# Six Strassen jobs instead of four, the mixing one job earlier, the down product three chunks behind

**Profile.** How to read it: one execution, slowest core, us unless ns; L and a number is a source line. 1 busy time by engine, 2 the same in 40 slices (tenths; PEclk the granted TensorE clock), 3 DMA queues, 4 the chain that set the end, 5 groups by cost and what they waited for, 6 DMA issues and landing times.

```text
span 534.7 us, 8324 instructions
## 1 busy us (share of the span) xinstructions
PE 519.4 (97%) x3150; PEld 312.8 (58%) x3150; DVE 392.6 (73%) x701; ACT 261.2 (49%) x457; POOL 185.0 (35%) x193
## 2 busy tenths in 40 slices
PE   7989989999999999999999999999989899999997
PEld 5434456556565655656565565656555455666586
DVE  8757775737887969888796988879674667565552
ACT  3786653455345363534536353453643976445510
POOL 1876783734324151432415143242501451000000
PEclk9889999999999999999999999999999999999999
DMA  8802020110202011020201102030170044001012
GB/s 257 334 1 40 0 25 16 21 21 1 40 0 40 2 20 21 2 39 2 40 0 21 21 0 42 0 80 1 47 131 28 14 80 98 1 2 39 1 40 80
DMA packets 45041, 22.06 MB, mean 41 GB/s; under 512 B 38828, under 2 KB 41672, under 8 KB 45000
## 3 DMA queue, kind: packets, MB, share of 16 engines
q1 hardware_dynamic: 45000, 21.52, 16.4%
HBM read 7.88 MB, written 4.19 MB: 23 GB/s over the span
## 4 chain that ended last, share of the span: by engine, by line
PE 82%; DVE 8%; ACT 5%; issue 3%; DMA 1%; POOL 1%; SPq 0%; ACTq 0%; DVEq 0%; POOLq 0%
PE Dn L691 24%; PE G L674 14%; PE U L674 13%; PE T L674 11%; PE U L715 5%; PE G L715 5%; PE T L715 4%; DVE a L1213 2%; ACT xn L816 2%; PE T L691 1%; PE G L691 1%; PE Dn L708 1%; DVE wn L1271 1%; ACT sil L996 1%; DVE stats L1098 1%
## 5 line engine op out<-in xcount | busy, mean ns | idle before, releaser
L691 PE MATMUL Dn<-wdn,act 128*128 128x256 f16 x1272 | 156.2, 273 | 3.0 <-DVE wdn L1093 2.4
L944 ACT ACTIVATE act<-a 128x512 f16<-128x512 f32 x116 | 73.1, 630 | 167.7 <-DVE a L1213 156.8
L691 PEld LDWEIGHTS Dn<-wdn,act 128*128 128x128 f16 x1272 | 124.3, 98 | 40.4 <-DVE wdn L1093 2.9
L674 PE MATMUL G<-xT,wug 128*128 128x512 f16 x402 | 99.3, 383 | 0.0
L1218 DVE SCALAR_TENSOR_TENSOR act<-act,a 128x512 f16<-128x512 f16 x116 | 97.7, 843 | 0.1
L674 PE MATMUL U<-xT,wug 128*128 128x512 f16 x402 | 97.7, 379 | 0.0
L1213 DVE SCALAR_TENSOR_TENSOR a<-U,beta,sil 128x512 f32<-128x512 f32 x67 | 49.9, 745 | 54.1 <-ACT sil L996 29.0
L674 PE MATMUL T<-xT,wug 128*128 128x512 f16 x348 | 79.8, 379 | 0.0
L674 PEld LDWEIGHTS U<-xT,wug 128*128 128x128 f16 x402 | 39.4, 98 | 47.5 <-DVE a L1213 0.3
L674 PEld LDWEIGHTS G<-xT,wug 128*128 128x128 f16 x402 | 39.3, 99 | 37.4 <-issue 3.7
L996 ACT ACTIVATE sil<-G,sug 128x512 f32<-128x512 f32 x67 | 45.4, 678 | 22.1 <-PE G L674 22.1
(11 more groups left out here) (206 smaller groups left out, 629.7 us busy)
## 6 DMA issues: line engine op xcount, KB each, us to landing
xs<-in_L_attn_x_dram SPq DMA_DIRECT2D x7, 512.0 KB, 11.2
out_dram<-xs SPq DMA_DIRECT2D x14, 256.0 KB, 2.1
wn<-in_L_ffn_W_up_dram SPq DMA_DIRECT2D x4, 256.0 KB, 4.7
wn<-in_L_ffn_W_gate_dram SPq DMA_DIRECT2D x4, 256.0 KB, 4.9
wds<-in_L_ffn_W_down_dram SPq DMA_DIRECT2D x2, 512.0 KB, 7.4
xs<-in_L_attn_x_dram SPq DMA_DIRECT2D x2, 256.0 KB, 3.0
out_dram<-xs SPq DMA_DIRECT2D x4, 128.0 KB, 1.9
xT<-xhl SPq DMA_TRANSPOSE x23, 3.0
```

Of the source, the lines that this page charges most:

```text
L674: mm = pe.matmul(banks[bank_of(K)][:, :], wug[:, kind, w, kb, c * P:(c + 1) * P], xT[:, fs, h, :, kb, :], start=(n == 0), stop=(n == 5))
L691: mm = pe.matmul(into[t // 2][:, (t % 2) * D:(t % 2 + 1) * D], acts[SLOT_OF[K]][:, a, t * P:(t + 1) * P], wdn[:, c, w, :], start=(c == 0 a ...
L944: sc.activation(acts[SLOT_OF[K]][:, HI], a32[:, N % NB, :], ACT.Copy, scale=1.0 / LO_UP)\
```

**Timings so far.**

| | before |
|---|---|
| median of 3 runs | 534.26 us (534.13 to 535.48) |
| profiled execution | 536.53 us, its span 534.7 us |
| TensorE matmul busy | 519.4 us, 97% |
| VectorE busy | 392.6 us, 73% |
| ScalarE busy | 261.2 us, 49% |
| GpSimd busy | 185.0 us, 35% |
| chain that ended last | TensorE 82%, VectorE 8%, ScalarE 5%, issue 3% |
| normalising one quarter of a group, ScalarE L816 | x92, mean 585 ns |

**Computes.**

```python
def ffn(x):                               # HIDDEN 256, INTER 1024
    x = fwht(x * SU_ug) / SCALE
    x_up = x @ W_up.T * (Wscale_ug[:INTER] * SCALE)
    x_gate = x @ W_gate.T * (Wscale_ug[INTER:] * SCALE)
    x = silu(x_gate) * x_up
    x = fwht(x * SU_dp) / SCALE
    return x @ W_down.T * (Wscale_dp * SCALE)

x = x + 0.5 * ffn(layernorm(x))
# Wr[i,j] = w0[i] * dv0**(j-i), Wc[i,j] = w1[j] * dv1**(j-i) for j >= i, else 0
x = x + einsum('bes,st->bet', layernorm(x), Wr + Wc) + bias
x = x + 0.5 * ffn(layernorm(x))
```

**Change tried.** Six jobs run in the Strassen form (three pairs, 12 steps `v`) and ten in the regular one. The operands of the first pair come from groups 2 and 3, and their sums are put where the weight preparation had its buffers. Mixing moves to jobs 2 to 9, GpSimd makes its two additions, and the bias is added in place. The down product follows three chunks behind; it still starts at chunk 11 and takes two chunks at a time until chunk 18. In the preparation, the scaling of the second half of the down weights and its first butterfly go from ScalarE and GpSimd to VectorE, the scaled copy of the down weights goes from VectorE to ScalarE, the scaling of the last gate and up rows moves ahead of the cast and the squares of the down weights, the statistics in job 1 move one chunk later, and eight more dummy matmuls run on TensorE. The down chunks between the Strassen products follow a table: fewer in steps 1 to 3 and 10 to 11.

```diff
     HT = TT // 2
-    PREP, MIX = 0, 1
-    MIX_JOB = [3, 4, 5, 6, 7, 8, 9, 10]
+    PREP, MIX, XTRA = 0, 1, 2
+    MIX_JOB = [2, 3, 4, 5, 6, 7, 8, 9]
     MIX_OF = {j: g for g, j in enumerate(MIX_JOB)}
...
-    NJC = 12
+    NJC = 10
     KC = NJC * NC
-    NP = 8
+    NP = 12
+    NS = NP // 4
+    def downs_at(K):
+        if K < LAG:
+            return []
+        return [2 * (K - LAG), 2 * (K - LAG) + 1] if K < 2 * LAG - 3 else [K - 3]
+    DOWN_NEXT = KC - 3
+    D_SLOTS = [(0, 1, 1, 1), (0, 1, 0, 1), (0, 1, 0, 1), (0, 1, 0, 1), (0, 1, 1, 1), (1, 1, 1, 1), (1, 1, 1, 1),
+               (1, 1, 1, 1), (1, 1, 1, 1), (1, 1, 0, 1), (0, 1, 0, 1), (0, 1, 0, 1)]
+    EVICT_IN = {4: NJC, 6: NJC + 1, 8: NJC + 2}
     NSTEP = 6
     C11, C12, C22, C21 = range(4)
-    A11, A12, A22, S1, S3, S2, S4 = range(7)
+    A22, S1, A11, A12, S3, S2, S4 = range(7)
+    S_MADE = {S1: 1, S3: 2, S2: 3, S4: 4}
     T1, T2, T3, T4 = range(4)
...
             pool.wait_ge(mx_ready, 1)
+            pool.wait_ge(wd_scaled[0], 1)
+            wd_butterfly(pool, 0, 0, wd_bfl[0])
             for b in range(2):
-                pool.wait_ge(wd_scaled, b + 1)
-                wd_butterfly(pool, 0, b, wd_bfl)
-            for b in range(2):
-                pool.wait_ge(wd_bfl, 2 * b + 2)
+                pool.wait_ge(wd_bfl[b], 2)
                 pool.wait_ge(wd_sq, b + 1)
-                wd_butterfly(pool, 1, b, wd_bfl)
+                wd_butterfly(pool, 1, b, wd_bfl[b])
             ln_scalars(PREP, 1)
             for b in range(2):
-                pool.wait_ge(wd_bfl, 2 * b + 6)
-                wd_butterfly(pool, 2, b, wd_bfl)
+                pool.wait_ge(wd_bfl[b], 4)
+                wd_butterfly(pool, 2, b, wd_bfl[b])
...
                 pool.wait_ge(x_ffn, g * TT + TT)
-                pool.wait_ge(x_mix, g)
-                pool.tensor_tensor(mixx, xs[:, g, :, :],
+                pool.wait_ge(xn_ready[MIX], g * TT + TT)
+                pool.tensor_tensor(xs[:, g, :, :], xs[:, g, :, :],
                                    bias[:, :].unsqueeze(1).to_broadcast([P, TT, D]), ALU.add).then_inc(bias_added, 1)
...
                                    ALU.mult).then_inc(done, 1)
+            def mix_sum(g):
+                pool.wait_ge(mixu_ready, 2 * g + 2)
+                pool.wait_ge(mixv_weighted, g + 1)
+                pool.tensor_tensor(mixu, mixu, mixv, ALU.add).then_inc(mixu_summed, 1)
+                pool.wait_ge(bias_added, g + 1)
+                pool.wait_ge(mixu_summed, g + 1)
+                pool.tensor_tensor(xs[:, g, :, :], xs[:, g, :, :], mixu, ALU.add).then_inc(x_mix, 1)
...
                 pool.tensor_tensor(Tf[:, T4], even[1], Tf[:, T2], ALU.subtract).then_inc(tf_ready, 1)
+            def w_combos_lo(i, kind):
                 for n, t in enumerate((T1, T3, T2, T4)):
...
-            def x_combos(i):
-                pool.wait_ge(x_mix, NGRP)
-                pool.wait_ge(xl_ready, XU * i)
+            def half_rows(k, h):
+                return xn_of[k][:, :, P * h:P * h + P]
+            def x_first_sum(i):
+                if i:
+                    pool.wait_ge(x_mix, NGRP)
+                if i == 2:
+                    pool.wait_ge(xl_ready, XU * i)
+                b = B_KIND[i]
+                pool.wait_ge(xn_ready[b], (B_LN[i] + 1) * TT)
+                pool.tensor_tensor(x_source(i, S1), half_rows(b, 0), half_rows(b, 1), ALU.add).then_inc(s_ready, 1)
+            def x_other_sums(i):
                 pool.wait_ge(xn_ready[PREP], (NJC + i + 1) * TT)
-                pool.wait_ge(xn_ready[MIX], (NGRP + i + 1) * TT)
-                def half_rows(k, h):
-                    return xn[:, k, :, P * h:P * h + P]
-                pool.tensor_tensor(x_source(S1), half_rows(MIX, 0), half_rows(MIX, 1), ALU.add).then_inc(s_ready, 1)
-                pool.tensor_tensor(x_source(S3), half_rows(PREP, 0), half_rows(MIX, 0), ALU.subtract)\
+                pool.tensor_tensor(x_source(i, S3), half_rows(PREP, 0), half_rows(B_KIND[i], 0), ALU.subtract)\
                     .then_inc(s_ready, 1)
                 pool.wait_ge(s_ready, 4 * i + 1)
-                pool.tensor_tensor(x_source(S2), x_source(S1), half_rows(PREP, 0), ALU.subtract).then_inc(s_ready, 1)
+                pool.tensor_tensor(x_source(i, S2), x_source(i, S1), half_rows(PREP, 0), ALU.subtract)\
+                    .then_inc(s_ready, 1)
                 pool.wait_ge(s_ready, 4 * i + 3)
-                pool.tensor_tensor(x_source(S4), half_rows(PREP, 1), x_source(S2), ALU.subtract).then_inc(s_ready, 1)
+                pool.tensor_tensor(x_source(i, S4), half_rows(PREP, 1), x_source(i, S2), ALU.subtract)\
+                    .then_inc(s_ready, 1)
...
                     w_combos(0, UP)
+                    w_combos_lo(0, UP)
+                    w_combos(1, GATE)
                 if j == 2:
-                    w_combos(1, GATE)
+                    w_combos_lo(1, GATE)
+                if j == NJC - 1:
+                    x_other_sums(0)
                 if g is not None:
                     ln_scalars(MIX, g)
+                    if j == NJC - 2:
+                        ln_scalars(XTRA, 0)
+                    mix_weight(g, 0, xn[:, MIX], mixp, (xn_ready[MIX], g * TT + TT), mixp_ready)
                     mix_bias(g)
-                    mix_weight(g, 0, xn[:, MIX], mixp, (xn_ready[MIX], g * TT + TT), mixp_ready)
                     mix_weight(g, 1, mixv, mixv, (mixv_ready, 2 * g + 2), mixv_weighted)
-            ln_scalars(MIX, NGRP)
-            x_combos(0)
-            ln_scalars(PREP, NJC + 1)
-            ln_scalars(MIX, NGRP + 1)
-            x_combos(1)
-            for u in range(XU):
-                x_unit_lo(pool, XU + u)
+                    mix_sum(g)
+                if j == NJC - 2:
+                    x_first_sum(0)
+            for i in range(1, NS):
+                ln_scalars(MIX, B_LN[i])
+                ln_scalars(PREP, NJC + i)
+                x_first_sum(i)
+                x_other_sums(i)
+                for u in range(XU):
+                    x_unit_lo(pool, XU * i + u)
...
                 if K == LAG:
-                    pe.wait_ge(wdlo_ready, 3 * 4)
-                if K >= LAG:
-                    down(K - LAG)
+                    pe.wait_ge(wdlo_ready, NC)
+                    pe.wait_ge(wd_dn_ready, 4)
+                for K_down in downs_at(K):
+                    down(K_down)
             pe.wait_ge(wT_lo, 8)
...
                     step_3(UP, v - 1)
-                downs(0 if v == 6 else 1)
+                downs(D_SLOTS[v][0])
                 step_2(GATE, v)
...
                     step_4(UP, v - 1)
-                downs(1)
+                downs(D_SLOTS[v][1])
                 step_3(GATE, v)
                 step_1(UP, v)
-                downs(0 if v == 3 else 2 if v == 6 else 1)
+                downs(D_SLOTS[v][2])
                 step_4(GATE, v)
                 step_2(UP, v)
-                downs(0 if v < 4 else 1)
+                downs(D_SLOTS[v][3])
             step_3(UP, NP - 1)
...
-            def wd_scale(b):
-                if b == 0:
-                    sc.wait_ge(cols_ready, 1)
-                sc.wait_ge(wd_in[b], 16)
-                sc.activation(wds[:, 1, b], wds[:, 0, b], ACT.Copy,
-                              scale=cols[:, C_WSD.start + b:C_WSD.start + b + 1]).then_inc(wd_scaled, 1)
+            def wd_scale_first():
+                sc.wait_ge(cols_ready, 1)
+                sc.wait_ge(wd_in[0], 16)
+                sc.activation(wds[:, 1, 0], wds[:, 0, 0], ACT.Copy,
+                              scale=cols[:, C_WSD.start:C_WSD.start + 1]).then_inc(wd_scaled[0], 1)
...
-                sc.wait_ge(wd_scaled, b + 1)
+                sc.wait_ge(wd_scaled[b], 1)
                 if b:
...
+            def wd_hi_down(r):
+                sc.wait_ge(wdhi_ready, 2 * r + 2)
+                sc.activation(wdn[:, r:NC:4, HI_DN, :], wdn[:, r:NC:4, HI, :], ACT.Copy, scale=1.0 / LO_UP)\
+                  .then_inc(wd_dn_ready, 1)
...
                     wT_copy(2)
-                    wd_square(0)
                 if K == 1:
-                    scale_rows(3)
                     wd_square(1)
...
                     wdT_copy(K - 6)
+                if 7 <= K < 11:
+                    wd_hi_down(K - 7)
...
             xT0_copy(LO)
-            wd_scale(0)
+            wd_scale_first()
             scale_rows(1)
+            wT_copy(1)
             scale_rows(2)
-            wT_copy(1)
             sc.wait_ge(sug_ready, 1)
...
                 elif u == A22:
-                    sc.wait_ge(xn_ready[MIX], (NGRP + i + 1) * TT)
+                    sc.wait_ge(xn_ready[B_KIND[i]], (B_LN[i] + 1) * TT)
                 else:
-                    sc.wait_ge(s_ready, 4 * i + u - 2)
+                    sc.wait_ge(s_ready, 4 * i + S_MADE[u])
                 if n >= len(stage):
...
                     sc.wait_ge(xT_in, (NJC - 1) * 32)
```

(169 more changed lines are left out.)

26 lines of the change are left out of this document (4 added, 22 removed).

**Estimate beforehand.** The prediction took TensorE, busy for 97% of the span, to bound the kernel. Its terms: 534.3 - 5.2 - 2 - 1.5 - 1.5 + 1.5 + 0.5 = about 526 us, range 521.5 to 531.

**Effect.** Run time went up by 3.1%.

The kernel became slower: 551.26 us (median of 5, 550.11 to 555.11) against 535.25 us on the same chip, a ratio of 1.031 (95% interval 1.027 to 1.035). The profiled execution took 550.67 us, its span 548.1 us: 13.4 us more than the 534.7 us before.

The account below looks back on a forecast made before the run.

Parts of the forecast that it names:

- The matmuls saved: Gate and up products on TensorE: a third Strassen pair saves 24 matmuls of about 0.216 us, -5.2 us.
- The first chunks: Weight preparation: statistics later and copy to ScalarE, about -2 us; scaling of the last weight rows earlier, about -1.5 us.
- The way into the Strassen part: Entry to the Strassen jobs: operands need no just-mixed group, so waits of 1.6 and 1.4 us shrink, -1.5 us.
- The thin Strassen steps: First Strassen steps: mostly two down chunks instead of three, so the chain copy, add, product shows, +1.5 us.
- A lag of three chunks also leaves less room for VectorE's bursts: Down product three chunks behind: less room for VectorE's bursts, but two additions per group leave it, +0.5 us.
- strongest way to the slow side: VectorE's bursts stop TensorE about 0.7 us in eight mixing jobs, thin Strassen steps cost 5 us: about 536 us; slower 0.05.

**Why the prediction was wrong.**

The prediction was 526 us, and faster; 551.3 us were measured. The main cause is where GpSimd adds the bias. Before, GpSimd wrote the sum into its own buffer ahead of its first weighting (at 160.35 us in job 4, with the weighting at 166.50), at a time when VectorE was idle now and then. The change adds it in place, so it must wait for ScalarE's normalising, stands behind the first weighting, and then runs exactly when VectorE has its split (the low halves of the rows for a coming job), its scans and the low-half subtractions of the activations on hand. With the bias addition alone put back for six of eight groups the kernel took 540.9 us, 10.4 us less.

Where the 13.4 us of span went, measured between the starts of the same products on TensorE, less the TensorE work that differs (2.59 us for the gate and up products of a chunk, 1.31 for a down chunk, 9.07 for the 42 matmuls of a Strassen step):

| stretch | before, us | after, us | more TensorE work after | lost after |
|---|---|---|---|---|
| start to chunk 12 | 70.16 | 64.83 | 1 down: 1.3 | -6.6 |
| chunk 12 to 24 | 47.03 | 61.52 | 7 down: 9.2 | 5.3 |
| chunk 24 to 72 (jobs 3 to 8) | 187.20 | 196.64 | 0 | 9.4 |
| chunk 72 to the first Strassen product | 95.96 | 38.16 | 16 chunks less: -62.4 | 4.6 |
| Strassen steps 0 to 3 | 51.30 | 53.84 | 2 down less: -2.6 | 5.2 |
| step 4 to the end | 83.10 | 133.15 | 4 steps, 10 down: 49.4 | 0.7 |

The last column adds up to 18.6 us; the third Strassen pair takes 5.2 of them away again. Two rows are settled by single edits to the changed kernel, in their profiled executions. With the bias addition put back, jobs 3 to 8 took 187.4 us, so that 9.2 of the 9.4 us came back there; with ScalarE's casts of the combined weights (the sums of weight blocks for the Strassen products) one chunk later, chunks 12 to 24 took 56.4 us, 5.1 of the 5.3.

Point by point:

- **The matmuls saved.** A third Strassen pair has 24 matmuls of 0.216 us less: 5.2 us. This held: the trace has 192 gate and up matmuls less and 168 Strassen matmuls more, with four down chunks in it a step takes 14.3 us in both kernels, and the whole last part loses only 0.7 us.
- **The first chunks.** The forecast was 3.5 us won. By chunk 12 it was 6.6 us: the wait for the down weights fell from 2.4 to 0.6 us, that for scaled rows went, and so did two of 1.5 and 1.0 us for butterflies that the forecast had not counted. But the forecast stopped there. GpSimd's combinations of weights come behind the statistics that the change moved a chunk later, while ScalarE is asked to cast the first of them one chunk sooner; GpSimd was late, ScalarE stood 3.35 and 0.61 us for it, VectorE 7.9 us for ScalarE, and TensorE 3.7 us for the eviction behind them. With the casts one chunk later the kernel took 546.0 us, 5.2 us less. The forecast counted the waits removed, and left out, at nothing, the casts asked for sooner. Moving the statistics back was not run.
- **The way into the Strassen part.** Forecast 1.5 us won; measured 4.6 us lost up to the first Strassen product, and a wait of 2.8 us for a copy by ScalarE in the step behind it. The waits of 1.6 and 1.4 us that the forecast set out to shorten are 0 and twice 0.5 us now, but the last mixing job now stands right ahead of the Strassen part, and in it VectorE has the operands' low halves to make as well: TensorE waited 3.8 us for an eviction. No run took this apart, so its cause is argued and not shown.
- **The thin Strassen steps.** Forecast 1.5 us, measured 5.2, in which the 2.8 us for the copy are. The mechanism was right and the size was off: three chunks behind leave no stock of down chunks as filler. With the lag of three alone put into the kernel before, the whole kernel took 542.2 us instead of 535.5 us, and its first four steps lost 4.3 us.
- **"A lag of three chunks also leaves less room for VectorE's bursts, but two additions per group leave it: +0.5 us".** This is the step that failed. Jobs 3 to 8 lost 9.4 us. It took the two additions as work that leaves VectorE (2 x 1.21 us in a job) and put at nothing what GpSimd's instructions hold up: each of the two additions holds up a subtraction of VectorE (2.42 and 2.18 instead of 0.68 us), and so does the bias addition in its new place (2.83).

How the hold-ups become time is seen by setting side by side, for jobs 4 to 7, the two halves of a job between VectorE's products, and their sum. TensorE has 4 x 3.9 = 15.6 us of work in each half:

| kernel | chunk 4 to 8, us | chunk 0 to 4 of the next job, us | a job, us |
|---|---|---|---|
| before, and with a lag of three | 15.6 | 15.6 | 31.2 |
| before with additions on GpSimd, at eleven or three chunks | 16.6 | 14.6 | 31.2 |
| after with the bias addition put back | 16.6 | 14.6 | 31.2 |
| after with the additions on VectorE | 17.8 | 14.0 | 31.8 |
| after, and with a lag of four | 18.7 | 14.0 | 32.8 |

From chunk 4 to 8 VectorE is busy without a gap in all of them. From chunk 0 to 4 it catches up, but in none of these kernels in less than 14.0 us: some 10.7 us of that are work, and it stands 3.2 us for ScalarE's silu of chunks 3 and 4. By these values a job bears about 31.2 - 14.0 = 17.2 us in its second half (an estimate), and what goes beyond is paid in full: 0.6 us with 17.8, 1.6 with 18.7. The two additions on GpSimd cost nothing by themselves (535.0 us against 535.5 in the kernel before, 540.4 against 542.2 with the lag of three), since a job could bear them; they cost 7.7 us behind the moved bias addition, as the kernel with them back on VectorE took 543.6 us. The two gains of 10.4 and 7.7 us overlap and must not be added.

The behaviour below it shows in the timeline: a low-half subtraction of VectorE that starts while a GpSimd addition or weighting runs ends 0.55 us after it, and takes up to 2.83 instead of 0.68 us. It could be read before the change too: in job 4 of the kernel before, the one subtraction that started beside a weighting by GpSimd took 2.42 us. The Trainium skill, "SBUF — State Buffer", section "Who interferes with whom", says that a VectorE instruction with two SBUF inputs contends with a GpSimd instruction that reads SBUF, and that the later one waits for the whole of the other. The trace agrees, with 2.83 us beside 0.68; and the products of VectorE that read PSUM and one SBUF tensor keep their 0.74 us beside a running GpSimd, which fits as well.

The forecast's strongest way to the slow side named VectorE's bursts behind the short lag at about 0.7 us for each of eight mixing jobs, thin Strassen steps at 5 us, and 536 us in all (its own terms, put in place of +0.5 and +1.5, give 534.7). The direction was that, and the 5 us were met; a mixing job lost 1.6 us and not 0.7. The reason was another too: a lag of three alone left a job at 31.2 us, and GpSimd's instructions in the burst, which that way did not name, made it 32.8.

Left open: whether a lag of eleven would have borne the 18.7 us was not run (four chunks did not, a job stayed at 32.8 us), and neither was it run which part of the bias edit counts, its place in the list, its wait or its buffer; nor were the bias addition and the cast put back together (by their single gains about 551.3 - 10.4 - 5.2 = 536 us, an estimate).

**What to carry to other kernels.**

When work moves from VectorE to GpSimd, price it by what it holds up and not by what it takes off: list the VectorE instructions with two SBUF inputs in the stretch where the GpSimd instruction will run. An addition made in place gets a new predecessor, and so a new place in time; look at what else runs there. And when a wait is shortened, follow the engines that now get their work sooner, or are asked for it sooner, at least one job further.

**What the runs showed of the hardware.**

The hold-up works in both directions and hands itself on. The bias addition of GpSimd takes 2.36 us in its old place and 3.32 us behind VectorE's split; the split itself (1.22 us alone) had taken 2.17 us behind the first weighting; and the subtraction behind both took 2.83 us. In three instructions in a row each engine waits for the other. The two scans of VectorE, 2.33 us in other jobs, took 4.48 us once in the last mixing job, with GpSimd's instructions beside them:

```profile
350.85 4.48 DVE L1341 TENSOR_TENSOR_SCAN wn<-coef,xn 128x512 f32<-128x512 f32 x2
```

The long stop of TensorE cost clock as well: after the 3.73 us wait, 24 down matmuls took 4.45 us in the chain instead of 2.62 us. The mean granted clock was 1.00 of full speed from 80 to 84 us, 0.65 from 88 to 92 us and 1.00 again from 92 us on, so part of that stretch ran at the lower level of 1.2 GHz.
